# Reordering the first layer, the seam to the square, and the last layer of a four-layer graph network

**Profiler page.** The page is one execution under the profiler, slowest core; times in us unless marked ns, Lnnn a source line. Parts: engine busy times, 40 slices in busy tenths (PEclk is TensorE's granted clock), DMA queues, the critical chain, the costliest instruction groups (busy, mean ns, idle before and its releaser), DMA issues.

```text
span 920.8 us, 14855 instructions
## 1 busy us (share of the span) xinstructions
PE 854.3 (93%) x6083; PEld 796.7 (87%) x6083; DVE 567.7 (62%) x1381; ACT 294.0 (32%) x596; POOL 169.8 (18%) x214
## 2 busy tenths in 40 slices
PE   6999989959989978899999999999979999999996
PEld 5999989949878778899999999999968887888885
DVE  4675686895499977977696769541434232334554
ACT  4152424254233344344344435333114122210000
POOL 3152414121132240123021302110120000002222
PEclk9999999998999999999999999999999999999999
DMA  9234214122436354020102000000940000292033
GB/s 306 71 127 183 89 74 139 39 66 104 181 118 210 112 164 135 23 70 1 47 24 70 1 1 1 1 1 2 262 104 1 1 1 1 66 237 64 6 87 91
DMA packets 70547, 75.50 MB, mean 82 GB/s; under 512 B 3728, under 2 KB 60368, under 8 KB 69456
## 3 DMA queue, kind: packets, MB, share of 16 engines
q1 hardware_dynamic: 61872, 49.19, 18.2%
q0 software_dynamic: 7168, 25.17, 8.0%
q10 hardware_dynamic: 1440, 0.20, 0.1%
HBM read 50.34 MB, written 24.22 MB: 81 GB/s over the span
## 4 chain that ended last, share of the span: by engine, by line
PE 69%; DVE 19%; ACT 6%; DMA 3%; issue 2%; ACTq 1%; POOL 0%; POOLq 0%; DVEq 0%; SPq 0%
PE ring L713 14%; PE ring L737 10%; PE ring L767 9%; PE att L663 9%; PE ring L612 8%; PE ring L677 4%; DVE r_plain L1282 4%; DVE r_plain L1285 4%; PE ring L683 3%; DVE unwanted_plain L1263 3%; PE ring L752 3%; PE ring L755 2%; ACT r_plain L969 1%; ACT xq L1019 1%; PE ring L621 1%
## 5 line engine op out<-in xcount | busy, mean ns | idle before, releaser
L713 PE MATMUL ring<-r,at_hi 128*128 128x256 f32 x1024 | 191.8, 288 | 0.0
L713 PEld LDWEIGHTS ring<-r,at_hi 128*128 128x128 f32 x1024 | 158.9, 191 | 0.0
L713 PE MATMUL ring<-r,at_lo 128*128 128x256 f32 x512 | 144.8, 283 | 0.0
L663 PE MATMUL att<-h_ext_plain,r_plain 128*128 128x129 f32 x1024 | 126.7, 281 | 15.6 <-ACT r_plain L969 15.3
L663 PEld LDWEIGHTS att<-h_ext_plain,r_plain 128*128 128x128 f32 x1024 | 121.3, 196 | 19.5 <-ACT r_plain L969 11.9
L969 ACT ACTIVATE r_plain<-r_plain,e_d 128x1024 f32<-128x1024 f32 x64 | 73.1, 1149 | 126.4 <-DVE r_plain L1285 126.4
L713 PEld LDWEIGHTS ring<-r,at_lo 128*128 128x128 f32 x512 | 97.8, 191 | 0.0
L612 PE MATMUL ring<-r,at_hi 128*128 128x256 f32 x512 | 96.6, 289 | 0.7 <-DVE at_lo L1216 0.5
L737 PE MATMUL ring<-at_hi,r 128*128 128x512 f32 x256 | 83.1, 399 | 4.6 <-DVE turned L1379 4.6
L1567 POOL TENSOR_TENSOR neg_m<-mv,minus_t 128x8 f32<-128x8 f32 x24 | 16.5, 686 | 384.3 <-DVE mv L1312 183.7
L1282 DVE SCALAR_TENSOR_TENSOR r_plain<-r_plain,e_d 128x1024 f32<-128x1024 f32 x64 | 81.6, 1274 | 4.9 <-issue 4.7
(11 more groups left out here) (140 smaller groups left out, 1449.6 us busy)
## 6 DMA issues: line engine op xcount, KB each, us to landing
r_plain<-shift_row SPq DMA_DIRECT2D x8, 1024.0 KB, 4.8
square_kept<-r POOLq DMA_DIRECT2D x32, 256.0 KB, 2.6
xq<-in_x_dram SPq DMA_DIRECT2D x8, 512.0 KB, 8.6
r_plain<-in_adj_dram SPq DMA_DIRECT2D x8, 512.0 KB, 9.2
transposed_kept<-at_hi POOLq DMA_DIRECT2D x8, 512.0 KB, 3.9
transposed_kept<-at_lo POOLq DMA_DIRECT2D x8, 512.0 KB, 4.6
r_plain<-dst_row SPq DMA_DIRECT2D x8, 512.0 KB, 4.1
r_plain<-in_adj_dram POOLq DMA_DIRECT2D x8, 512.0 KB, 4.9
```

The costliest lines, as they stand in the source:

```text
L663: last = nc.tensor.matmul(att[:, k0, k * (D + 1):(k + 1) * (D + 1)], pt(g)[:, (b0 + k) * P:(b0 + k + 1) * P], h_ext[:, b % S, jb, :], star ...
L713: nc.tensor.matmul(ring[:, b, 0:S * D], a[:, jb, ib * P:(ib + 1) * P], z(hop, lo)[:, jb, :], start=(jb == 0 and n == 0), stop=False)
```

**Starting point.**

| what | value |
|---|---|
| time, median of 3 runs | 926.58 us (923.83 to 927.39) |
| time of the profiled execution | 922.55 us |
| its span in the profile | 920.8 us |
| PE (TensorE) busy | 854.3 us, 93% |
| PEld (weight loads, beside PE) busy | 796.7 us, 87% |
| DVE (VectorE) busy | 567.7 us, 62% |
| ACT (ScalarE) busy | 294.0 us, 32% |
| POOL (GpSimd) busy | 169.8 us, 18% |
| chain that ended last | PE 69%, DVE 19%, ACT 6%, DMA 3% |

**Reference program.**

```python
x = _layernorm(x + L0(x, adj))   # agg = (si + sj + adj*w_r + g_b) @ x ; agg @ weight + bias
x = _layernorm(x + L1(x, adj))   # h = x@w; softmax(leaky_relu(e_src + e_dst), masked by adj > 0) @ h
x = _layernorm(x + L2(x, adj, adj))  # Chebyshev hops of order 2 with adj, times Theta1, relu
x = _layernorm(x + L3(x, adj, adj))  # sum over k of adj^k @ x @ weight_1[:, :, k], k = 0..3, for two (equal) adjacencies
```

**Change tried.**

1. Last layer: `conv_products` is split in two, and for two rows the products of X are issued ahead of those of U. The matmuls are the same.
2. The rounding of X of pair 0 and of the weights of the last layer (`x_high`, `w3_high`, `x_low`, `w3_low`) stands inside the last Chebyshev pass instead of behind it.
3. The two attention tiles that stood ahead of the first square stand behind it; the tiles are moved by one or two units, and maxima and transposes are spread otherwise.
4. First layer: two rows are multiplied before their mixes; maxima, norms, transposes and copies stand elsewhere in the order.
5. The loads of the plain adjacency behind the square are shared by two queues (even blocks on POOL's, odd ones on SP's).

```diff
-        SQ_TILES = {0: (2, 3), 1: (4, 5), 2: (6, 7), 5: (8, 9), 6: (10, 11), 7: (12, 13), 8: (14, 15)}
-        SQ_SHIFT = {7: 4, 10: 5, 13: 6}
-        SQ_MAXIMA = (2, 2, 2, 1, 0, 2, 2, 2, 3, 0, 4, 4, 3, 3, 1, 1)
+        SQ_TILES = {0: (0, 1), 1: (2, 3), 2: (4, 5), 3: (6, 7), 6: (8, 9), 7: (10, 11), 8: (12, 13), 9: (14, 15)}
+        SQ_SHIFT = {2: 3, 5: 4, 11: 5, 14: 6}
+        SQ_MAXIMA = (0, 5, 3, 7, 0, 0, 0, 2, 2, 6, 0, 2, 1, 2, 3, 3)
...
@@ sync @@
+            sp.wait_ge(unit_ready, place["sq", 2 * NB - 1] + 1)
+            sp.wait_ge(at_saved, 32 * NB)
+            for n in range(1, NB, 2):
+                sp.dma_start(at_lo_plain[:, :, n * P:(n + 1) * P], adj_c[n]).then_inc(plain_in[n], 16)
...
@@ tensor @@
-            def conv_products(p, ib):
+            def conv_products_x(p, ib):
                 if ib % 2 == 0:
                     pe.wait_ge(freed["d"], order[place["t3", p, ib // 2]])
+                b = bank("z", p, ib)
...
+            def conv_products_u(p, ib):
                 if ib % 4 == 0:
                     pe.wait_ge(freed["d"], order[place["ut", p, ib // 4, S - 1]])
-                b = bank("z", p, ib)
...
...
-                for ib in range(NB):
+                for ib in range(0, 6, 2):
                     relation_hop(p, ib)
-                    relation_mix(p, ib)
+                    relation_hop(p, ib + 1)
...
+                    relation_mix(p, ib)
+                    relation_mix(p, ib + 1)
...
+                turn(p - 1, 0)
+                relation_hop(p, 6)
+                relation_mix(p, 6)
+                heads(p - 1, 0)
...
-            attend(0)
-            attend(1)
             for u in range(2 * NB):
                 square(u)
-                if u == 0:
+                if u == 1:
                     turn_dst(B - S - 1)
-                    turn_shift(3)
                     turn(PAIRS - 1, 0)
...
-                for ib in range(4):
-                    conv_products(p, ib)
+                for ib in range(0, 4, 2):
+                    conv_products_x(p, ib)
+                    conv_products_x(p, ib + 1)
+                    conv_products_u(p, ib)
+                    conv_products_u(p, ib + 1)
...
@@ scalar @@
+                norm0(p, 0)
                 copy_heads(p - 1, 0)
...
-                norm0(p, 0)
-            expo(2)
-            expo(3)
+            expo(0)
+            expo(1)
...
             for p in range(PAIRS):
                 more = p + 1 < PAIRS
+                if not more:
+                    x_high(0)
+                    w3_high()
...
-                else:
-                    x_high(0)
-                    w3_high()
...
@@ vector @@
-                relation(p, 4)
-                if p > 1:
-                    maximum(S * (p - 2) + 1, 0, 2)
-                relation(p, 5)
-                if p > 1:
-                    maximum(S * (p - 2) + 1, 2, 4)
...
                 relation(p, 6)
                 if p > 1:
-                    maximum(S * (p - 2) + 1, 4, 6)
+                    maximum(S * (p - 2) + 1, 0, 4)
                 if p == PAIRS - 1:
-                    scores(1)
+                    scores(0)
                 relation(p, 7)
-                if p > 1:
-                    maximum(S * (p - 2) + 1, 6, NB)
-            scores(2)
-            scores(3)
-            begun = S * S * NB
+                if p == PAIRS - 2:
+                    maximum(S * (p - 2) + 1, 4, NB)
+            scores(1)
+            begun = S * S * NB - NB // 2
...
                 if more:
                     for t in HOP_TILES[0]:
                         scores(base + t)
+                else:
+                    x_low(0)
+                    w3_low()
...
-                if not more:
-                    x_low(0)
-                    w3_low()
...
@@ gpsimd @@
-            for n in range(NB):
+            for n in range(0, NB, 2):
                 pool.dma_start(at_lo_plain[:, :, n * P:(n + 1) * P], adj_c[n]).then_inc(plain_in[n], 16)
```

More of the change, by code:

```diff
@@ L223, in zq @@
             return ((r3r, r4r), (r0r, r1r))[q][lo][:].rearrange("p (n s d) -> p n s d", n=NB, s=Q4)
-        SQ_TILES = {0: (2, 3), 1: (4, 5), 2: (6, 7), 5: (8, 9), 6: (10, 11), 7: (12, 13), 8: (14, 15)}
-        SQ_SHIFT = {7: 4, 10: 5, 13: 6}
-        SQ_MAXIMA = (2, 2, 2, 1, 0, 2, 2, 2, 3, 0, 4, 4, 3, 3, 1, 1)
-        assert sum(SQ_MAXIMA) == 4 * NB
+        SQ_TILES = {0: (0, 1), 1: (2, 3), 2: (4, 5), 3: (6, 7), 6: (8, 9), 7: (10, 11), 8: (12, 13), 9: (14, 15)}
+        SQ_SHIFT = {2: 3, 5: 4, 11: 5, 14: 6}
+        SQ_MAXIMA = (0, 5, 3, 7, 0, 0, 0, 2, 2, 6, 0, 2, 1, 2, 3, 3)
+        assert sum(SQ_MAXIMA) == 4 * NB + NB // 2
         place, kinds = {}, []
@@ L265, in gnn_kernel @@
         unit("a", "wsd")
-        for ib in range(3):
+        for ib in range(4):
             unit_at(ib)
[L268 to L271, removed]
+        for ib in range(0, NB, 2):
             unit("d", "row", 0, ib)
[L273 to L276, removed]
+            unit("d", "row", 0, ib + 1)
+            if ib == 0:
+                unit_at(4)
+            if ib == 2:
+                unit_at(5)
+                unit_at(6)
+            if ib == 4:
+                unit_at(7)
+                unit_x(1, 0)
+        unit_x(1, 1)
         for p in range(1, PAIRS):
@@ L283, in gnn_kernel @@
                 unit("d", "row", p, ib)
-                if ib == 4:
+                if ib == 5:
                     if p == PAIRS - 1:
@@ L287, in gnn_kernel @@
                     unit_turn(p - 1, 0)
-                if ib == 5:
+                if ib == 6:
                     unit_head(p - 1, 0)
@@ L291, in gnn_kernel @@
                         unit_x(p + 1, 0)
[L292 to L298, removed]
-                    if p > 1:
-                        unit("a", "shift", S * p - 2 * S)
+            unit("a", "dst", S * p - S)
+            unit_turn(p - 1, 1)
+            if p + 1 < PAIRS:
+                unit_x(p + 1, 1)
+            unit_head(p - 1, 1)
+            if p > 1:
+                unit("a", "shift", S * p - 2 * S)
         for u in range(2 * NB):
             unit("d", "sq", u)
-            if u == 0:
+            if u == 1:
                 unit("a", "dst", B - S - 1)
-                unit("a", "shift", 3)
                 unit_turn(PAIRS - 1, 0)
-            if u == 1:
+            if u == 2:
                 unit_head(PAIRS - 1, 0)
                 unit_turn(PAIRS - 1, 1)
-            if u == 2:
+            if u == 3:
                 unit("a", "dst", B - 2)
                 unit_head(PAIRS - 1, 1)
-            if u == 3:
+            if u == 4:
                 unit("a", "dst", B - 1)
@@ L489, in _ @@
             dst_to_row(5)
+            keep_h(6)
             spread_dst(5)
-            shift_to_row(3)
-            keep_h(6)
             dst_to_row(6)
             keep_h(7)
+            shift_to_row(3)
             dst_to_row(7)
@@ L740, in conv_hop @@
                 ready(last, "ut", p, half, s)
-            def conv_products(p, ib):
+            def conv_products_x(p, ib):
                 if ib % 2 == 0:
                     pe.wait_ge(freed["d"], order[place["t3", p, ib // 2]])
+                b = bank("z", p, ib)
+                for s in range(S):
+                    for n, (lo, w) in enumerate(((0, 0), (1, 0), (0, 1))):
+                        nc.tensor.matmul(ring[:, b, s * 2 * D:(s + 1) * 2 * D], x_tt(ib // 2, lo)[:, ib % 2, s, :],
+                                         w3_parts[w][:, 0:2 * D], start=(s == 0 and n == 0), stop=False,
+                                         skip_group_check=True)
+            def conv_products_u(p, ib):
                 if ib % 4 == 0:
                     pe.wait_ge(freed["d"], order[place["ut", p, ib // 4, S - 1]])
-                b = bank("z", p, ib)
+                b = place["z", p, ib] % RING
                 for s in range(S):
-                    half = ring[:, b, s * 2 * D:(s + 1) * 2 * D]
                     for n, (lo, w) in enumerate(((0, 0), (1, 0), (0, 1))):
[L752 to L756, removed]
+                        last = nc.tensor.matmul(ring[:, b, s * 2 * D:(s + 1) * 2 * D],
+                                                u_tt(s, lo)[:, (ib % 4) * P:(ib % 4 + 1) * P],
+                                                w3_parts[w][:, 2 * D:4 * D], start=False, stop=(n == 2),
+                                                skip_group_check=True)
                 ready(last, "z", p, ib)
@@ L781, in _ @@
             ready(nc.tensor.matmul(ring[:, bank("wsd"), 0:2], att_w_t, a_sd[:], start=True, stop=True), "wsd")
-            for ib in range(3):
+            for ib in range(4):
                 transposes_adj(ib)
-            for ib in range(2):
+            for ib in range(0, NB, 2):
                 relation_hop(0, ib)
+                relation_hop(0, ib + 1)
                 relation_mix(0, ib)
[L787 to L796, removed]
+                relation_mix(0, ib + 1)
+                if ib == 0:
```

(114 more changed lines are left out.)

**Predicted.** The prediction took TensorE, busy 93% of the span, as the bound where the change acts. Its terms, 7.5 + 6 + 6 + 2.5 = 22 us, off 926.6 gave 904.6, so 905 us, range 897 to 915.

**Effect.** The edit saved 2.6% of the run time.

The changed kernel takes 901.72 us (median of 4, 899.65 to 902.23) against 926.47 us of the kernel before: a ratio of 0.974, 95% interval 0.9719 to 0.9762. In a later comparison on one chip it took 902.26 us against 924.29 us (0.9766, 0.9744 to 0.9787). The profiled executions differ by less than the first medians, 920.8 to 899.8 us of span, since that of the kernel before (922.55 us) was quicker than all four executions behind the median (923.83 to 927.39 us). The traces therefore account for 21.0 us.

What follows compares the result with a forecast made beforehand.

Steps and rivals of the forecast that it cites:

- Products of X ahead of those of U: Last layer: about 1.3 us of X matmuls cover eight waits for U's second low part, 8.2 us in all; -7.5 us.
- Rounding of X and the weights inside the last Chebyshev pass: Start of last layer: the 4.6 us wait leaves the path and the clock, costing 1.6 us, stays up; -6 us together.
- Seam of the first layer and the square: Between first layer and square, 184 to 207 us: squares in front and earlier norms win about half back; -6 us.
- 10.2 us of idle time: TensorE's idle time in 184 to 207 us, holding waits on attention tiles and 4.8 us on norms; half expected back.
- the clock loss that it counted on halving: Behind the gap at the seam: a granted clock of 0.87 costs 3.0 us; half expected back.
- Smaller waits of the first layer and the split loads: First layer's reordered maxima and the split loads of the adjacency: -2.5 us together, by estimate.
- The way to a slower kernel: Square stage bound by VectorE, attention tiles late, TensorE's clock lower in several gaps: about 932 us; chance of slower 0.03.

**Why the prediction was right, term by term.**

The forecast was 22 us less, 905 us in a range of 897 to 915 us. Measured were 24.8 us less by the medians (901.72 us), 22.0 us less on one chip in the later comparison, and 21.0 us by the spans. The main cause is that TensorE no longer stops in the last layer, which gave 15.3 of the 21.0 us of span: by the medians the products' order alone gave 7.3 us, the moved rounding alone 6.2 us, and everything in front of them together 6.5 us. The sum came out near in part by luck: the seam gave 2.4 to 3.2 us of its 6, the split loads cost 1.7 us instead of helping, while the products of the last layer gave about 9 us for their 7.5 and the first layer 2.6 us or more for its part of 2.5.

**Products of X ahead of those of U, forecast 7.5 us: the mechanism was right, the size somewhat low.** Alone it gave 7.3 us by the medians. TensorE used to stand still eight times for about 1.0 us until VectorE had the second low part of U. X's products of two rows depend on nothing of U and take 1.52 us, longer than the wait they cover. In the trace the stretch from the first product of U to the closing pass fell by 9.1 us, more than the 8.2 us that the wait list gave; in that trace 3.2 us were lost again ahead of the layer, at a lower granted clock (0.96 in 100 to 190 and in 230 to 275, where the kernel before had 0.98 and 1.00), in work that the new order does not touch. Matmuls start every 0.1 to 0.2 us but are listed with 0.27 to 0.39 us each, so the list begins a wait only when the last one has drained.

**Rounding of X and the weights inside the last Chebyshev pass, forecast 6 us: right.** Alone it gave 6.2 us. It is the wait of 4.6 us and, on top, the clock behind it: in the 7 us after the gap the granted clock was 0.76 of 2.4 GHz on average, between the levels of 1.2 and 2.4 GHz, and it is 1.00 with the gap gone, worth 1.7 us. The 3.0 us of rounding sit where VectorE was idle and TensorE never waited for it.

**Seam of the first layer and the square, forecast 6 us: sized at about twice what the traces show or more.** The square starts 5.5 us earlier, but that is not the seam's gain. The first layer's last matmul already comes 2.6 us earlier (181.9 against 184.5), and two attention tiles, 32 matmuls or 3.7 us in the trace after (197.45 to about 201), now stand behind the first square and not ahead of it. From the first layer's last matmul to the square's last one it is 139.9 us instead of 142.3, so 2.4 us are won; eight transposes that take 0.8 us moved from ahead of that stretch into it, so 3.2 us is the most that the seam can be given. Over all traces the stretch takes 142.7 us on average in the three with the old order in front (142.3 to 143.4) and 140.6 us in the five with the new one (139.8 to 142.7), 2.1 us less. Two steps of the forecast failed. It set 10.2 us of idle time against the seam and expected half back; TensorE's waits there went only from 10.3 us (2.6, 2.9 and 4.8) to 6.8 us (0.7, 3.2 and 2.9), since VectorE's scores still stand in the way. The wait for the norms (4.8 us) is gone, but the products of the heads wait 3.2 us for a bank that VectorE frees with its last sum of the first layer, at 187.59 behind a tile's scores, and the transposes that waited for the norms wait 2.9 us for a bank that it frees with a low part of the square, at 220.91 behind two tiles' scores. And the clock loss that it counted on halving stayed: the window 184 to 207 has 0.85, or 0.15 x 23 = 3.5 us, where 207 to 230 had 0.87, or 3.0 us, and 299 to 322 has 0.93 where it had 1.00, another 1.6 us.

**Smaller waits of the first layer and the split loads, forecast 2.5 us together: the first part gave more, the loads cost time.** The first layer ends 2.6 us earlier in the trace after, and 4.4 us earlier on average over the traces (at 181.2 us in the five traces with the new order in front, at 185.6 us in the three with the old one). In that pair of traces the listed waits up to 184 us fell by about 1 us, and the granted clock in 100 to 184 was 0.98 before and 1.00 after, worth 0.02 x 84 = 1.7 us by estimate; since such a dip comes and goes between executions, how much of the gain is the new order's is not shown. The split loads were counted as a help. With two queues they overlap the square's last store, which ScalarE waits for before the first Chebyshev high part, and the time from that store's issue to ScalarE's start was 6.9 us, against 3.3 us with the plain adjacency loaded on one queue again. From the square's end to the last Chebyshev hop the two-queue kernel took 340.4 to 340.7 us in three traces and the one-queue kernel 338.7 and 338.9 us in two, so the loads cost about 1.7 us; in the kernel before it was 341.3 us. The medians on one chip differ by more, 902.26 and 898.88 us, but 2.4 us of that pair's spans lie ahead of the loads, where the granted clock was 0.85 against 0.93 in 184 to 230. The front as a whole gave 6.5 us in place of the 8.5 us forecast for its two terms.

The way to a slower kernel, a square stage bound by VectorE, did not happen. The attention waits fell from 15.3 to 8.0 us with all tiles of the first two batches between or behind squares, and in 184 to 322 us none of them is left. The likely reason, which no run isolates, is that squares need no tile and TensorE has them to do while VectorE forms scores.

**What to carry to other kernels.**

Where a product sums two operands and one of them comes late, issue the matmuls of the early operand first for as many banks as there are free; eight waits of 1 us vanished so, with the same matmuls. Work of VectorE that stands between two layers is worth its wait and the lower clock behind it, and is free in a pass where VectorE idles. Loads put on a second queue still share the DMA engines: look first whether a store stands among them that somebody waits for. And before an earlier start of a stage is credited to its own reordering, subtract what was won ahead of it and the work that was moved behind it: of 5.5 us here, 2.6 us had been won in the first layer.

**What was unexpected of the hardware.**

A store of 256 KB per issue that a waiting engine needed was seen by it 3.3 us after its issue with only one queue's work ahead of it, and 6.9 us after with four loads of 512 KB on another queue started 4.7 us earlier (323.12 against 327.86). More queues made the first dependent work later here, although they moved more: 229 GB/s in 321 to 344 against 211 GB/s with one queue.

One and the same kernel gets its lower clock in different places. In two traces of the changed kernel the granted clock in 184 to 230 was 0.93 and 0.85, and the second reached the end of the square 0.9 us later (322.7 against 321.8) though its first layer had ended 1.9 us earlier (180.0 against 181.9). In two traces with one queue it was 1.00 and 0.85 in 321 to 344, and yet the stretch from the square's last matmul to the last Chebyshev hop took 338.9 and 338.7 us, so the lower clock did not lengthen it.

The low clock follows the gaps when they are moved. In the trace after, with a gap of 3.2 us and one of 0.7 us (L643 for ScalarE's copy) ahead of the square, its first matmuls take 0.77 and 0.63 us instead of 0.39:

```profile
188.06 2.53 PE L643 MATMUL ring<-w,r_plain 128*128 128x130 f32 x10 [3.24 <-DVE xq L1260]
190.39 0.42 PE L655 MATMUL ring<-ident,shift 128*16 128x128 f32 x1
190.46 0.77 PE L681 MATMUL ring<-at_hi,r 128*128 128x512 f32 x1
191.03 0.63 PE L681 MATMUL ring<-at_lo,r 128*128 128x512 f32 x1
...
193.54 0.40 PE L681 MATMUL ring<-at_lo,r 128*128 128x512 f32 x1
```
